# Graph layer with routed experts: half of x2 in each routed row, no scatter of x2, two loops of passes on POOL, rising degree, bounds in registers

## The chip, the cores and the metric

One core of one Trainium2 chip. The metric is the device time of one execution in microseconds (us). Engines: PE (TensorE), DVE (VectorE), ACT (ScalarE), POOL (GpSimd) and SP (SyncE, here for transfers only).

## The reference, cut to what matters

```python
xn = layernorm(x)                                  # 6250 x 256
x2 = x + gnn(xn, src, dst) + mix(xn)               # 200000 edges, sorted by dst
#   gnn: per edge a score q[dst].k[src] in 8 heads, softmax over the edges of dst,
#        sum of v[src] by it, times Wa, blended with xn by sigmoid(skip)
#   mix: per head k = v = layernorm over 32 channels; kv = k^T v / N; out = q kv + xn
x3 = layernorm(x2)
g = x3 @ Wg + bg; top 2 of 8 experts, softmax over the two
out = x2 + sum over the two of w_e * (gelu(x3 @ W1[e] + b1[e]) @ W2[e] + b2[e])
```

Each node so has one row x2 and two expert outputs that are added to it.

## The kernel before, in words

*Prologue* (to some 500 us). Nodes are ranked by degree: `ngr` is the number of groups of 8 edges (ceil(degree / 8), at most 9), ten columns `kind` count the nodes of each number, and `place` is a node's place in that order, highest degree first. DVE, PE and ACT project x into q, k and v in pairs of tiles; k and v go to the table `kvd`, q, x and xn by POOL's indirect scatters to `sqd` in sorted order. The first transfers of SP are small columns of `dst` (`sup_i`, `firstd`), on which POOL's first 50 gathers wait.

*Passes.* 49 tiles of 128 nodes in sorted order. Each tile takes as many groups as its highest degree needs (8 edges a node and group). A pass is four groups, k = 0 to 3. For each group POOL issues 8 indirect gathers of 128 rows of k and v (256 KB each) into `kv[k]`, DVE multiplies by q (`prod`), reduces (`ex`), shifts by a running maximum (`hneg`, `nmax`, `corr`), ACT takes exponentials, DVE weighs v (`wv`, two halves), PE sums the eight slots, DVE adds to `acc`. POOL may start on a `kv` buffer when its last weighing is done (`vb_ready`), so it can be some three groups ahead.

*Turns.* In each pass one turn of the second half runs between the groups, for a tile whose groups are all done: DVE `finish` (k = 0), PE and DVE `residual` (x2, late k = 2), ACT's root and `normalise` (x3, late k = 3), then in the next turn the gate (`choose`, `gate_rows`), `place_rows` (early k = 2: `rowi`, the rows of the table `routed_rows` that the node's two copies get) and POOL's `scatter_rows` at the head of the pass after. A routed row holds x3, the node number, the first expert, and two weights. `select` picks the expert with most waiting rows; SP loads 256 rows of it (`rxs`), the tags (`rtag`) and W1 and W2 (1 MB each); PE and ACT compute it; DVE's `weight_rows` writes `ryst`, and POOL adds it to `out` with two accumulating scatters (`add_rows`). The first experts are taken when the eighth tile is sorted in (`gate_tab`: tile number above 6.5, `WARM` = 8); until then the same work is done on rows of zeros, and the accumulating scatters go to 128 dump rows. Turns that are left after the last pass run one after another.

*x2.* `scatter_x2` on POOL writes x2 to `out` at k = 2, `x2_landed` waits for it at k = 3. DVE's `residual` reads the tile number and copies the node numbers to `nid` for it.

*POOL's order in a pass*: two scatters of routed rows, 8 gathers, landing waits, 8 gathers, x2 scatter, 8 gathers, first accumulating scatter, 8 gathers, second accumulating scatter. Ahead of each indirect transfer a register is written with its bound.

*Final tiles.* Rows not taken by a turn, 11 tiles of 256. All eight experts' weights are loaded by ACT's queue, two experts ahead. Tile f: PE hidden layer with `xst` (L972), transposes of the next tile's `xs` (L955), second layer (L981); ACT gelus and the copy of the transposes; DVE reads the tags (L1721 to L1725), then `yst` (L1729, L1731); POOL adds both halves to `out` (L400), each waited for, then `y_free`. `xs` has one buffer. SP's order is tags of f + 1, then rows of f + 2.

```python
                    dve.wait_ge(S["tag_in"], 16 * f + 16)
                    dve.wait_ge(S["y_free"], f + 1)
                    ...
                    dve.sem_inc(S["tag_free"], 1)
```

## Time and profile before

| | |
|---|---|
| runs | 3588.1, 3589.35, 3590.41 us; median 3589.35 |
| profiled execution | 3589.24 us; span 3587.5 us; mean granted clock 0.877 |
| busy share of the span | PE 74%, DVE 76%, ACT 32%, POOL 68% |
| instructions by engine | PE 10932, DVE 6483, ACT 2835, POOL 2372 |
| DMA | 714.53 MB, mean 199 GB/s |

The page of a profile gives busy time of each engine, the span in 40 slices, DMA queues, the chain that ended last, the costliest groups of instructions and the DMA issues. L391 is the line of the helper `gather`, L396 of `scatter`, L400 of `scatter_add`; their groups are told apart by the tiles. "Issue" as a releaser means that the engine waited for nothing that the profile shows. Register and branch instructions aren't counted as busy. PE at clock 1.00 is at 2.4 GHz, at 0.50 at 1.2 GHz.

### The profile page before, as it was taken

The page shows a single profiled execution, that of the slowest core. Times are in us where ns is not written, and L with a number is a line of the kernel's source. Part 1 is how long each engine was busy: PE and PEld are TensorE (multiplying, and loading weights), DVE is VectorE, ACT ScalarE, POOL GpSimd, SP SyncE. Part 2 cuts the span into 40 slices and gives each one's busy share as a digit, 9 for nine tenths or more (in the row PEclk, how much of TensorE's full clock was granted, in tenths as well). Part 3 has the DMA queues.
Part 4 walks back from the last instruction along what each step waited for, and adds up shares of the span by engine and source line. Part 5 has one row for each costly group of instructions (what it writes and reads, how often), then busy time and mean ns, then how long its engine had stood idle before and what let it go on. Part 6 is the DMA issues. An engine that isn't in the chain of part 4 may idle for free.

```text
span 3587.5 us, 57598 instructions
## 1 busy us (share of the span) xinstructions
PE 2669.9 (74%) x10932; PEld 2084.8 (58%) x10933; DVE 2720.0 (76%) x6483; ACT 1155.4 (32%) x2835; POOL 2448.6 (68%) x2372
## 2 busy tenths in 40 slices
PE   3446537787777877778777787777877878778698
PEld 2323326666666666666666666566666666666587
DVE  4665658888888888888888888888888888885311
ACT  1211113333333333333333333333333333333222
POOL 6567247777777777777777777777777777772112
PEclk9778858998988889989998899999988889888899
DMA  6264446777767777777777677777777777774553
GB/s 84 81 100 150 174 127 195 218 218 224 240 206 227 216 239 227 223 225 216 242 224 226 200 220 243 238 222 227 219 239 239 221 225 221 231 231 113 172 150 77
DMA packets 392923, 714.53 MB, mean 199 GB/s; under 512 B 97310, under 2 KB 246107, under 8 KB 392765
## 3 DMA queue, kind: packets, MB, share of 16 engines
q0 software_dynamic: 180672, 477.71, 46.2%
q1 hardware_dynamic: 200492, 217.62, 19.4%
q10 hardware_dynamic: 11728, 18.89, 1.6%
q8 instruction: 8, 0.13, 0.0%
q14 instruction: 23, 0.18, 0.0%
HBM read 690.36 MB, written 80.03 MB: 215 GB/s over the span
## 4 chain that ended last, share of the span: by engine, by line
issue 34%; DVE 24%; POOL 15%; DMA 11%; PE 8%; DVEq 7%; POOLq 1%; ACT 0%; SPq 0%; ACTq 0%
POOL kv L391 10%; DMA kv<-kv_table,idx 7%; DVE wv L1455 5%; DVE ex L1434 3%; DVEq L1469 3%; POOL rows L391 2%; PE ps_h L972 2%; DVE prod L1430 2%; PE ps_y L981 2%; POOL sorted_nodes L396 1%; DVE acc L1462 1%; PE ps_out L874 1%; DMA out<-ryst,rtok 1%; PE ps_hid L867 1%; DVE hneg L1440 1%
## 5 line engine op out<-in xcount | busy, mean ns | idle before, releaser
L391 POOL DMA_INDIRECT kv<-kv_table,idx x1760 | 1765.6, 1003 | 536.8 <-issue 517.5
L838 PE MATMUL ps_sum<-wv,ident 128*128 128x264 f32 x3536 | 1069.8, 468 | 564.0 <-DVE wv L1455 563.7
L838 PEld LDWEIGHTS ps_sum<-wv,ident 128*128 128x128 f32 x3536 | 809.1, 234 | 809.5 <-DVE wv L1455 637.1
L1430 DVE TENSOR_TENSOR prod<-kv,q_ps 128x2048 f32<-128x2048 f32 x220 | 502.8, 2285 | 116.2 <-DMA kv<-kv_table,idx 98.6
L1455 DVE TENSOR_TENSOR wv<-kv,soft_ps 128x1056 f32<-128x1056 f32 x442 | 550.3, 1245 | 0.0
L1434 DVE TENSOR_REDUCE ex<-prod 128x64 f32<-128x2048 f32 x220 | 501.9, 2282 | 15.0 <-DVE rmine L1546 13.1
L874 PE MATMUL ps_out<-rw,rhid 128*128 128x256 f32 x1936 | 459.5, 391 | 0.0
L867 PE MATMUL ps_hid<-rxst,rw 128*128 128x256 f32 x1920 | 439.7, 382 | 0.0
L874 PEld LDWEIGHTS ps_out<-rw,rhid 128*128 128x128 f32 x1936 | 364.4, 193 | 87.0 <-issue 40.5
L867 PEld LDWEIGHTS ps_hid<-rxst,rw 128*128 128x128 f32 x1920 | 360.4, 193 | 44.8
L1017 ACT COPY m_tab<-nmax 128x8 f32 x220 | 43.4, 197 | 825.5 <-DVE corr L1449 820.8
L400 POOL DMA_INDIRECT out<-ryst,rtok x122 | 197.1, 1616 | 140.1 <-DVE ryst L1538 72.2
L1070 ACT ACT_TABLE_LOAD x115 | 147.5, 1283 | 403.8 <-PE ps_hid L867 403.8
L1018 ACT ACT_TABLE_LOAD x165 | 211.7, 1283 | 0.8
L1070 ACT ACTIVATE rhid<-ps_hid,b 128x256 f32<-128x256 f32 x480 | 188.5, 474 | 21.5 <-PE ps_hid L867 15.3
L396 POOL DMA_INDIRECT routed_rows<-xrow,rowi x122 | 124.1, 1018 | 45.6 <-issue 45.6
L400 POOL DMA_INDIRECT out<-yst,slot_tok x22 | 34.2, 1554 | 165.5 <-DVE yst L1731 122.0
L1031 ACT COPY q_ps<-qst 128x256 f32<-128x256 f32 x221 | 85.5, 387 | 157.2 <-DVE prod L1430 157.2
L797 PE MATMUL ps_t<-ident,xn 128*128 128x128 f32 x100 | 24.2, 336 | 144.9 <-DVE xn L1219 143.6
L1061 ACT ACTIVATE rxst<-ps_hid 128x512 f32<-128x512 f32 x60 | 35.8, 597 | 283.5 <-PE ps_hid L892 283.5
L797 PEld LDWEIGHTS ps_t<-ident,xn 128*128 128x128 f32 x100 | 11.1, 156 | 162.6 <-DVE xn L1219 162.6
L872 PE MATMUL ps_out<-rb,ones 1*128 1x256 f32 x242 | 84.4, 428 | 24.8 <-DMA rb<-L_ffn_b 16.0
(366 smaller groups left out, 3542.4 us busy)
## 6 DMA issues: line engine op xcount, KB each, us to landing
rw<-L_ffn_W SPq DMA_DIRECT2D x122, 1024.0 KB, 8.4
qst<-sorted_rows SPq DMA_DIRECT2D x224, 128.0 KB, 7.8
kv<-kv_table,idx POOLq DMA_INDIRECT x1760, 3.6
w<-L_ffn_W ACTq DMA_DIRECT2D x16, 1024.0 KB, 8.4
fx<-sorted_rows SPq DMA_DIRECT2D x61, 256.0 KB, 3.6
rxs<-routed_rows SPq DMA_DIRECT2D x61, 256.0 KB
kv_table<-kvst SPq DMA_DIRECT2D x50, 256.0 KB
stg<-x SPq DMA_DIRECT2D x50, 128.0 KB, 2.2
```

Of the source, the lines that this page charges most:

```text
L391: pool.indirect_dma_start(out=dst_ap, out_offset=None, in_=table, in_offset=bass.IndirectOffsetOnAxis(ap=idx_ap, axis=0), bounds_check=bou ...
L396: pool.indirect_dma_start(out=table, out_offset=bass.IndirectOffsetOnAxis(ap=idx_ap, axis=0), in_=src_ap, in_offset=None, bounds_check=bou ...
L400: pool.indirect_dma_start(out=table, out_offset=bass.IndirectOffsetOnAxis(ap=idx_ap, axis=0), in_=src_ap, in_offset=None, bounds_check=bou ...
L838: ins = mm(ps_sum[k % 2][:, 0:SW], ident[:, :], wv[:, s * SW:(s + 1) * SW], start=(s == 0), stop=(s == SLOTS - 1))
L867: ins = mm(ps_hid[q % 2][:, h, :], rw1[:, c, c0:c0 + P], rxst[:, c, :], start=(c == 0), stop=(c == HALVES - 1), skip_group_check=True)
L874: ins = mm(ps_out[:, b * D:(b + 1) * D], rhid[:, c, b * P:(b + 1) * P], rw2[:, c, :], start=False, stop=(c == HC - 1))
L1018: ac(weight[k], ex[k][:, :], ACT.Exp)
L1070: ins = ac(rhid[:, c, :], ps_hid[q % 2][:, h, :], ACT.Gelu, bias=b1[:, bass.ds(e * HC + c, 1)])
L1430: return tt(prod[:, :].rearrange("p (s f) -> p s f", s=SLOTS), kv[k][:, :, 0:D], bcast(q, [P, SLOTS, D]), ALU.mult)
L1434: return red(ex[k][:, :], prod[:, :].rearrange("p (a d) -> p a d", d=DK), X, ALU.add)
L1455: return tt(wv[:, :].rearrange("p (s d h) -> p s d h", s=SLOTS, h=H)[:, sl], kv[k][:, sl, D:KVW].rearrange("p s (d h) -> p s d h", h=H), b ...
L1469: return dve.value_load(sched[0:1, bass.ds(entry, 1)], min_val=0, max_val=NT * GROUPS - 1)
```

## The change

- `out` is set to zero by one transfer on ACT's queue at the start. x2 is no longer scattered. Each of a node's two routed rows carries half the mean and half the deviation of x2, so that x3 times the one plus the other is x2 / 2, and that half is added to the row's expert output before the accumulating scatter: in the turns ACT makes `rhalf` (two operations in `slot1`), in the final tiles DVE makes `half`; both scalings of the output become one operation with a second tile. In the final tiles SP's load of the next rows waits for the halves of the tile before (`xs_half`), since both read `xs`.
- POOL's passes are two loops: `idle` passes without accumulating scatters, while no expert can have rows (to three turns after the eighth tile's), and `busy` ones with them.
- The order of nodes is lowest degree first; places without a node are last.
- q has two buffers instead of four.
- Bounds of indirect transfers are written to registers once.

```diff
-XW = D + 4
+XW = D + 6
+TAGS = XW - D
-        qst = [sb(att, f"qst{k}", [P, D]) for k in range(UNROLL)]
+        qst = [sb(att, f"qst{b}", [P, D]) for b in range(2)]
...
                 sp.wait_ge(S["r_h_ps"], 4 * j + 4)
+                sp.wait_ge(S["r_half"], j + 2)
                 sp.wait_ge(S["scattered"], 32 * j + 64)
                 load_first(row, e)
...
                     sp.wait_ge(S["tile_q"], UNROLL * i + k + 1)
-                    load_q(k, UNROLL * i + UNROLL + 2 + k)
+                    load_q(k % 2, UNROLL * i + 4 + k)
...
             def load_rows(f):
                 sp.wait_ge(S["xs_free"], f + 1)
+                sp.wait_ge(S["xs_half"], f + 1)
...
+            last_node = pool.to_reg(N - 1)
+            last_row = pool.to_reg(NP - 1)
...
-            def rows_landed(j):
+            def rows_landed(j, n):
                 pool_wait(pool, S["scattered"], 32 * j + 32)
                 pool.sem_inc(S["scat_free"], 1)
-                pool_wait(pool, S["r_added"], 32 * j + 32)
+                pool_wait(pool, S["r_added"], 32 * n + 32)
                 pool.sem_inc(S["r_y_free"], 1)
-            def scatter_x2(j):
-                pool_wait(pool, S["x2_ready"], j + 1)
-                scatter(pool, out, nid[:, 0:1], x2[:, :], N - 1, S["x2_out"])
-            def x2_landed(j):
-                pool_wait(pool, S["x2_out"], 16 * j + 16)
-                pool.sem_inc(S["x2_free"], 1)
+            def rows_landed_only(j):
+                pool_wait(pool, S["scattered"], 32 * j + 32)
+                pool.sem_inc(S["scat_free"], 1)
+                pool_wait(pool, S["r_y_ready"], 2 * j + 2)
+                pool.sem_inc(S["r_y_free"], 1)
...
+            idle = pool.value_load(counts[0:1, 3:4], min_val=1, max_val=PASSES)
+            busy = pool.value_load(counts[0:1, 4:5], min_val=1, max_val=PASSES)
+            with pool.Fori(0, idle) as i:
+                for k in range(UNROLL):
+                    if k == 0:
+                        scatter_rows(i)
+                    if k == 1:
+                        rows_landed_only(i)
...
+            with pool.Fori(0, busy) as n:
+                i = idle + n
+                for k in range(UNROLL):
+                    if k == 0:
+                        scatter_rows(i)
+                    if k == 1:
+                        rows_landed(i, n)
+                    if k == 3:
+                        add_rows(i, n, 0)
...
+                add_rows(i, n, 1)
...
+            act.wait_ge(S["ffn_const"], 5)
+            act.dma_start(out.rearrange("(t p) f -> p t f", p=P), bcast(zrows[:, 0:D].unsqueeze(1), [P, NT, D]))\
+                .then_inc(S["zone_out"], 16)
...
             def slot1(j):
+                act.wait_ge(S["r_tag_in"], 16 * j + 16)
+                act.wait_ge(S["r_xs_in"], 16 * j + 16)
+                act.wait_ge(S["r_y_ready"], 2 * j + 4)
+                for b in range(2):
+                    ins = ac(rhalf[:, b, :], rxs[:, b, :], ACT.Identity, bias=rtag[:, b, 4:5], scale=rtag[:, b, 5:6])
+                ins.then_inc(S["r_half"], 1)
                 gelus(j, (2, 3))
...
-            link(ts(ngr[:, :], ngr[:, :], float(KINDS - 1), None, ALU.min))
+            link(ts(ngr[:, :], ngr[:, :], float(KINDS - 2), None, ALU.min))
+            link(ts(end_f[:, :], node_f[:, :], float(N) - 0.5, float(KINDS - 1), ALU.is_gt, ALU.mult))
+            link(tt(ngr[:, :], ngr[:, :], end_f[:, :], ALU.max))
             for j in range(KINDS):
-                ins = ts(kind[:, j * NT:(j + 1) * NT], ngr[:, :], float(KINDS - 1 - j), None, ALU.is_equal)
+                ins = ts(kind[:, j * NT:(j + 1) * NT], ngr[:, :], float(j), None, ALU.is_equal)
...
+            link(ts(cnt_f[:, 3:4], turn_f[0:1, 1, WARM - 1:WARM], 3.0, None, ALU.add))
+            link(ts(cnt_f[:, 4:5], cnt_f[:, 0:1], -1.0, None, ALU.add))
+            link(tt(cnt_f[:, 3:4], cnt_f[:, 3:4], cnt_f[:, 4:5], ALU.min))
...
+                dve.wait_ge(S["r_half"], j + 1)
                 for b in pairs:
-                    ts(ryst[:, b, :], ps_out[:, b * D:(b + 1) * D], rmine[:, b, 1:2], None, ALU.mult).then_inc(S["r_y_ready"], 1)
+                    stt(ryst[:, b, :], ps_out[:, b * D:(b + 1) * D], rmine[:, b, 1:2], rhalf[:, b, :], ALU.mult, ALU.add)\
+                        .then_inc(S["r_y_ready"], 1)
...
+                ts(xrow[:, D + 4:D + 6], fmv[:, 0:3:2], 0.5, None, ALU.mult)
...
             def residual(j, ln):
-                r = dve.value_load(rho[0:1, bass.ds(j + 1, 1)], min_val=0, max_val=NT - 1)
-                dve.wait_ge(S["x2_free"], j + 1)
-                ln(v.tensor_copy(nid[:, :], nodes[:, bass.ds(r, 1)]))
                 dve.wait_ge(S["res_ps"], j + 1)
...
+                    dve.wait_ge(S["xs_in"], 16 * f + 16)
+                    for b in pairs:
+                        ts(half[:, b, :], xs[:, b, :], tag[:, b, 5:6], tag[:, b, 4:5], ALU.mult, ALU.add).then_inc(S["dve_half"], 1)
+                    dve.wait_ge(S["dve_half"], 2 * f + 2)
+                    dve.sem_inc(S["xs_half"], 1)
                     dve.sem_inc(S["tag_free"], 1)
```

## Rows read from the trace of the kernel before

**Rows 1.** Groups, the last of 1000:3000 us: busy, mean ns, idle before.

```profile
L391 POOL DMA_INDIRECT kv<-kv_table,idx x1760 | 1765.6, 1003 | 536.8 <-issue 517.5
L400 POOL DMA_INDIRECT out<-ryst,rtok x122 | 197.1, 1616 | 140.1 <-DVE ryst L1538 72.2
L400 POOL DMA_INDIRECT out<-yst,slot_tok x22 | 34.2, 1554 | 165.5 <-DVE yst L1731 122.0
...
L396 POOL DMA_INDIRECT out<-x,nid x40 | 42.3, 1058 | 12.2 <-issue 12.2
```

**Rows 2.** POOL in order of time, one pass. Start us, duration us, [idle before].

```profile
2018.96 1.02 POOL L396 DMA_INDIRECT out<-x,nid  x1 [0.30 <-issue]
...
2045.09 1.03 POOL L396 DMA_INDIRECT routed_rows<-xrow,rowi  x1 [0.30 <-issue]
...
2094.84 1.02 POOL L396 DMA_INDIRECT routed_rows<-xrow,rowi  x1 [0.30 <-issue]
```

**Rows 3.** DVE in order of time, the same pass.

```profile
2042.56 0.27 DVE L1572 TENSOR_SCALAR rowi<-rowf,dead 128x2 int32<-128x2 f32 x1 [0.16 <-DVE prow L1570]
...
2049.08 0.21 DVE L1449 TENSOR_TENSOR corr<-nmax,m_tab 128x8 f32<-128x8 f32 x1
...
2050.02 0.42 DVE L1579 TENSOR_TENSOR x<-ps_turn,fx 128x256 f32<-128x256 f32 x1
...
2065.20 2.29 DVE L1430 TENSOR_TENSOR prod<-kv,q_ps 128x2048 f32<-128x2048 f32 x1 [1.99 <-DMA kv<-kv_table,idx]
...
2093.05 0.23 DVE L1572 TENSOR_SCALAR rowi<-rowf,dead 128x2 int32<-128x2 f32 x1 [0.16 <-DVE prow L1570]
```

**Rows 4.** Waits of DVE, 1000 to 3000 us: us in total, times, longest.

```profile
DVE prod L1430 <- DMA kv<-kv_table,idx: 51.1, 36, 2.4
...
DVE prod L1430 <- issue: 3.4, 4, 0.9
```

**Rows 5.** POOL in order of time, turns behind the last pass.

```profile
3279.98 1.02 POOL L396 DMA_INDIRECT routed_rows<-xrow,rowi  x1 [0.31 <-issue]
...
3303.79 1.03 POOL L396 DMA_INDIRECT routed_rows<-xrow,rowi  x1 [0.30 <-issue]
```

**Rows 6.** All engines in order of time, one final tile.

```profile
3541.12 0.35 DVE L1731 TENSOR_SCALAR yst<-yst,mine 128x256 f32<-128x256 f32 x1
3542.36 1.55 POOL L400 DMA_INDIRECT out<-yst,slot_tok  x1 [7.27 <-DVE yst L1731]
...
3543.92 7.07 PE L972 MATMUL ps_h<-xst,w 128*128 128x256 f32 x32
...
3550.82 0.60 PE L955 MATMUL ps_x<-ident,xs 128*128 128x128 f32 x4
...
3551.09 0.21 DVE L1721 CAST slot_tok<-tag 128x1 int32<-128x1 f32 x2 [6.16 <-POOLq L757]
...
3551.68 0.16 DVE L1725 TENSOR_TENSOR mine<-mine,tag 128x2 f32<-128x2 f32 x1
3552.74 0.38 SPq L590 DMA_DIRECT2D tag<-routed_rows  x1
...
3558.17 7.07 PE L972 MATMUL ps_h<-xst,w 128*128 128x256 f32 x32
```

**Rows 7.** The tile xs: min/median/max.

```profile
L585 SPq MOVE xs<-routed_rows x13: 29/29/29, 3403.5 to 3568.3; - x13
...
DMA to landing us min/median/max: 2.6/5.5/7.4
```

**Rows 8.** PE in order of time, two groups of sums.

```profile
2033.94 3.83 PE L838 MATMUL ps_sum<-wv,ident 128*128 128x264 f32 x16 [3.40 <-DVE wv L1455]
...
2059.39 5.67 PE L838 MATMUL ps_sum<-wv,ident 128*128 128x264 f32 x16 [5.10 <-DVE wv L1455]
```

**Rows 9.** DMA queues and issues: packets, MB, share; KB each, us to landing.

```profile
q1 hardware_dynamic: 200492, 217.62, 19.4%
...
block_firsts<-dst SPq DMA_DIRECT2D x1, 6.5 KB, 11.4
```

More of the change, by code:

```diff
@@ L79 @@
 SPL = 10
-REL = 25
+REL = 24
 def bcast(ap, dims):
@@ L295, in build @@
         fst = sb(att, "fst", [P, 6])
[L296 removed]
+        fmv = sb(att, "fmv", [P, 3])
         frs = sb(att, "frs", [P, 1])
@@ L308, in build @@
         rowi = sb(att, "rowi", [P, 2], I32)
-        nid = sb(att, "nid", [P, 1], I32)
         back = sb(att, "back", [P, 8])
@@ L340, in build @@
         yst = sb(xp, "yst", [P, 2, D])
-        tag = sb(xp, "tag", [P, 2, 4])
+        tag = sb(xp, "tag", [P, 2, TAGS])
+        half = sb(xp, "half", [P, 2, D])
         mine = sb(xp, "mine", [P, 2, 3])
@@ L367, in build @@
         p_ready = [sem(f"p_ready{k}") for k in range(UNROLL)]
-        q_in = [sem(f"q_in{k}") for k in range(UNROLL)]
+        q_in = [sem(f"q_in{b}") for b in range(2)]
         w_of = [sem(f"w_of{b}") for b in range(2)]
@@ L517, in expert @@
                 return sp.value_load(sel_i[0:1, 1:2], min_val=0, max_val=NE - 1)
-            for k in range(UNROLL):
-                load_q(k, k + 2)
+            for b in range(2):
+                load_q(b, b + 2)
             load_tile(1)
@@ L565, in _ @@
                 sp.sem_inc(S["step"], 1)
-            for k in range(UNROLL):
-                sp.wait_ge(q_in[k], 16 * passes + 16)
+            for b in range(2):
+                sp.wait_ge(q_in[b], 32 * passes + 16)
                 sp.sem_inc(S["step"], 1)
@@ L715, in _ @@
             for b in range(2):
-                scatter_add(pool, out, rtok[b][:, 0:1], ryst[:, b, :], NP - 1, S["r_added"])
+                scatter_add(pool, out, rtok[b][:, 0:1], ryst[:, b, :], last_row, S["r_added"])
                 pool.wait_ge(S["r_added"], 16 * b + 16)
             passes = pool.value_load(counts[0:1, 0:1], min_val=1, max_val=PASSES)
-            with pool.Fori(0, passes) as i:
+            idle = pool.value_load(counts[0:1, 3:4], min_val=1, max_val=PASSES)
+            busy = pool.value_load(counts[0:1, 4:5], min_val=1, max_val=PASSES)
+            with pool.Fori(0, idle) as i:
                 for k in range(UNROLL):
@@ L754, in _ @@
                     pool_wait(pool, S["y_ready"], 2 * f + b + 1)
-                    scatter_add(pool, out, slot_tok[b][:, 0:1], yst[:, b, :], NP - 1, S["added"])
+                    scatter_add(pool, out, slot_tok[b][:, 0:1], yst[:, b, :], last_row, S["added"])
                     pool_wait(pool, S["added"], 32 * f + 16 * b + 16)
@@ L1082, in slot1 @@
             def slot1(j):
+                act.wait_ge(S["r_tag_in"], 16 * j + 16)
+                act.wait_ge(S["r_xs_in"], 16 * j + 16)
+                act.wait_ge(S["r_y_ready"], 2 * j + 4)
+                for b in range(2):
+                    ins = ac(rhalf[:, b, :], rxs[:, b, :], ACT.Identity, bias=rtag[:, b, 4:5], scale=rtag[:, b, 5:6])
+                ins.then_inc(S["r_half"], 1)
                 gelus(j, (2, 3))
@@ L1405, in _ @@
             v.memset(ryst[:, :, :], 0.0)
+            v.memset(rhalf[:, :, :], 0.0)
+            v.memset(fmv[:, :], 0.0)
             v.memset(sel_now[:, :], 0)
             v.memset(rowi[:, :], NOROW)
-            v.memset(nid[:, :], NOROW)
             v.memset(sel_i[:, 0:1], ZONE)
@@ L1420, in _ @@
             dve.sem_inc(S["x3_ready"], 1)
+            dve.sem_inc(S["r_half"], 1)
+            dve.sem_inc(S["r_y_ready"], 2)
             def column(tab, t, w):
@@ L1730, in _ @@
                         dve.wait_ge(S["y_used"], 2 * f + b + 3)
-                        ts(yst[:, b, :], yst[:, b, :], mine[:, b, 2:3], None, ALU.mult).then_inc(S["y_ready"], 1)
+                        stt(yst[:, b, :], yst[:, b, :], mine[:, b, 2:3], half[:, b, :], ALU.mult, ALU.add).then_inc(S["y_ready"], 1)
+            dve.sem_inc(S["xs_half"], 1)
 def kernel(**inputs):
```

97 lines of the change are left out of this document (50 added, 47 removed).

## The prediction

> **What bounds the kernel now.** I read the page for the shares, then by stage the groups, the order of time of each engine, and the waits. A pass of the main loop is 32 gathers, so 1760 gathers are 55 passes [rows 1]. In order of time POOL starts its next indirect transfer 0.30 us after the last one ends, whatever lies between, and one pass is 2094.84 - 2045.09 = 49.75 us [rows 2]. By its rows that is 32 x (1.003 + 0.30) + 2 x (1.02 + 0.30) for routed rows + 2 x (1.62 + 0.30) for accumulating scatters + one x2 scatter = 41.7 + 2.6 + 3.8 + 1.35 = 49.5. POOL is full: the pass is its queue. DVE is close behind. It idles before the first product of a pass, 51.1 us in 36 of some 40 passes, yet where no transfer is named that gap is already 3.4 / 4 = 0.85 us of its own reading of the schedule [rows 4]. The real wait is so 1.42 - 0.85 = 0.57 us, and DVE's own pass about 49.75 - 0.5 = 49.25 us. After the passes come turns of 3303.79 - 3279.98 = 23.8 us [rows 5], which PE, ScalarE and DVE set as one chain. Then follow 11 tiles (22 scatters of yst, [rows 1]) of 3558.17 - 3543.92 = 14.25 us, all of it PE [rows 6].
>
> **The parts, and their cost.**
>
> *x2 scatter gone.* POOL loses 1.058 + 0.30 = 1.36 us a pass [rows 1, 2]: 48.4. DVE loses the reading of the tile number and the copy into nid, which precede x2: between the correction's start (2049.08) and x2's (2050.02) lie 0.94 us [rows 3], of which some 0.15 stay, since the next small operation needs about that; so -0.8. It gains one two-column operation (0.1) for the halved mean and deviation; ryst's scaling becomes one that also adds a tile, at the same 256 columns, which I take at nothing. DVE's own pass becomes 49.25 - 0.7 = 48.55. There is a third loop: POOL's scatter of routed rows waits for rowi, the gathers of step 0 follow it, and their landing lets DVE go on to the next rowi. From scatter to product it is 2065.20 - 2045.09 = 20.1, from product to the end of the next rowi 2093.28 - 2065.20 = 28.1 [rows 2, 3]; over 54 passes the means are 19.6 and 28.2. To wake POOL takes 0.9 us (yst's end at 3541.47, its scatter at 3542.36 [rows 6]). That makes 48.7, 49.1 in the pass shown. Three limits within half a microsecond: I take 48.75, a gain of 1.0 a pass. At best (POOL's queue alone) it is 1.36, at worst 0.55, where the third loop is at its upper end.
>
> *No accumulating scatter in the idle passes.* From the reference's dst and the kernel's own formulas I work out the groups of each tile: before 7, 6 x3, 5 x19, 4 x22, 3 x4; after the same numbers in reverse, 220 groups and 55 passes either way. The seventh-index tile is done in turn 9 instead of 12, so 12 passes are idle and 43 busy. An idle pass frees POOL of another 3.8 us, but DVE at 48.55 and the third loop stand; it gains 1.2 instead of 1.0. Passes in all: 43 x 1.0 + 12 x 1.2 = **-57 us** (-30 to -77).
>
> *Rising degree.* The last tile is done in turn 56 instead of 57, so 59 turns instead of 60 and 4 behind the passes instead of 5: **-23.8 us**. In such a turn POOL's x2 scatter lay beside the chain, and ScalarE's two half operations fall in its wait for PE; nothing more.
>
> *Bounds in registers.* One register write ahead of each indirect transfer goes. Between two gathers stands one such write, and the idle time is 536.8 / 1760 = 0.305 us [rows 1]; between the last scatter_add of a pass and the next routed scatter stand the loop's branch, its additions, four waits and a write, and it is 0.30 too [rows 2]. POOL's sequencer does them under the running transfer, so **0**. The other bound is below. The Trainium skill, "DMA: Bandwidth & Descriptors", section Anatomy of one DMA, puts dispatch by the sequencer at about 50 ns; an estimate by it, were each write of that size and uncovered, is 36 x 0.05 = 1.8 us off POOL's pass. The trace's constant 0.30 speaks against it, and DVE's own pass would stop the gain anyway.
>
> *ScalarE's halves in a pass.* Two operations of 256 columns before the second gelus, where ScalarE waits for PE; the waits behind it (SP's for r_half) end before the scatter that SP waits for too. SP's q loads have two buffers instead of four, and still two steps of 12 us lead. 0; were that cover gone, one late q load would hold DVE some us a pass.
>
> *Zeroing out.* 6.55 MB by ScalarE's queue from 4 us on. At queue q1's rate (217.62 MB in 19.4% of 3587.5 us, 313 GB/s [rows 9]) it is 21 us of all DMA engines. The first link of the chain is block_firsts, 11.4 us to landing [rows 9], and behind it POOL's gathers. Beside 1 KB packets I give it **+4 us** (0, if the engines have room; +21, if all of it is served first).
>
> *The final tiles.* Here the change adds a wait. SP may load tile f+1's rows into xs only after xs_half, and DVE makes half(f) after it has waited for y_free, that is, after both scatters of tile f-1 have landed. PE's order in tile f is hidden(f), transposes of xs(f+1), then second(f): everything behind those transposes waits for that load. Count from hidden(f)'s start, 3543.9 [rows 6]: once POOL's second scatter has landed DVE gets y_free and copies slot_tok at 3551.09, the last tag operation ends at 3551.84; two halves at 0.35 to 0.4 each (the row of yst's scaling) make 3552.6; SP starts a transfer 0.9 us after its release, as the tag row shows (3552.74 - 3551.84), 3553.5; landing takes 2.6 to 7.4, median 5.5 [rows 7]. The longer ones stood beside a weight load that is over by then, so I take 2.7: 3556.2, PE goes on at 3556.3 instead of 3550.8. That is 5.5 us. In the tiles where a weight load stretches the scatters y_free comes up to 1.9 us later (offsets 7.4 to 9.3, mean 8.2 over ten tiles, of which one is shown); with that 6.2 on average. Then the clock: in the loop 16 matmuls of PE take 3.83 us after 3.4 us of idle and 5.67 after 5.1 [rows 8]; over all 55 groups with 4.5 to 5.5 us of idle the mean is 6.15, of which this is one. So an idle PE comes back at 1.2 GHz for a while and loses 2.3, and I take 2.5 at 6.2 us. 8.7 us a tile. Tile 0 is spared (nothing to wait for in y_free, and rows(1) need be there only 10 us later), ten tiles pay: **+87 us** (10 x (5.5 + 1.4) = +69 to 10 x (8.5 + 3.0) = +115). The Trainium skill, "TensorE: Matmul & The Clock Gate", section HAM oscillation, says that a PE that waits for a transfer in each tile starts each tile at the low clock; by it all ten lose, and without it the stage would cost 62.
>
> Sum: 3589.24 (the profiled execution, 1.7 us over its span and 0.1 below the median of the runs) - 57 - 24 + 87 + 4 = **3599 us**.
>
> **Rivals.**
> - *PE keeps its clock over the stall.* Place: second(f) in the ten tiles; price 2.5 us each. The stage decides the sign from (57 + 24 - 4) / 10 = 7.7 us a tile on; at 6.2 the sum is 3574, faster. For it: some 16-matmul groups after 3.4 us of idle run at full clock [rows 8]. Against: none after 4.5 us did. A landing and y_free at their lowest would lead to the same side.
> - *The rows come in time.* If half(f) were not behind the scatters of tile f-1, the stage stays at 14.25 a tile, and 3589 - 57 - 24 + 4 = 3512. The order in the code is against it.
> - *The passes gain half.* DVE's own pass or the third loop holds at 49.2: -30 instead of -57, 3626. For it: a third of the passes show only the 0.85 us before their first product, so DVE is nearly the bound already.
> - *Register writes count.* A register move on SP's queue lasts 29 ns [rows 7]; were POOL's writes of that size and uncovered (36 a pass), POOL's pass is 47.3, but DVE's stays 48.55 and the third loop is 0.3 shorter: 0.2 more a pass, 3588, no change.
>
> **Chances.** Forecast 0.50 (its own range 3584 to 3615), clock kept or short stall 0.20, rows in time 0.05, half the gain or a dearer start 0.18, register writes 0.07. About 0.2%, 7 us, is what a measurement here can tell from no change. Faster is the second and third case and a little of the first; same is the fourth rival and the lower part of the forecast. 0.26, 0.22, 0.52. Range 3560 to 3645.
>
> **What would show it.** Right: a PE gap of 5 to 8 us before the transposes in ten tiles, released by the load of xs, period 22 to 23.5; passes of 48.5 to 49; four turns of 23.8; POOL's gap still 0.30; POOL waiting for rowi in idle passes. Wrong: gaps of 0.27 or less, a stage that stays at 14.25, passes under 48.3 or above 49.3, a first scatter of routed rows over 10 us later than now.

## The result, and the profile after

The changed kernel takes 3610.72 us (median of five runs, 3603.37 to 3613.54), the kernel before 3589.35 (3587.64 to 3590.41): ratio 1.0055, 95% interval 1.0041 to 1.007. It is slower by 21 us, where 3599 was forecast, 10 us slower. The sign came out, and so did the main mechanism, the wait in the final tiles; the terms of the start, the passes and the tiles had the wrong size, the start's by some 13 us in the trace.

The page of the changed kernel: its head, groups (busy us, mean ns | idle before), and DMA issues (KB each, median us to landing).

```profile
span 3611.3 us, 54571 instructions
...
L393 POOL DMA_INDIRECT kv<-kv_table,idx x1760 | 1763.0, 1002 | 536.8 <-issue 531.6
...
L402 POOL DMA_INDIRECT out<-ryst,rtok x96 | 155.5, 1620 | 157.1 <-DVE ryst L1575 104.1
...
L402 POOL DMA_INDIRECT out<-yst,slot_tok x22 | 34.3, 1561 | 247.9 <-DVE yst L1773 158.8
L398 POOL DMA_INDIRECT routed_rows<-xrow,rowi x120 | 122.1, 1017 | 94.2 <-DVE rowi L1611 53.1
...
out<-zrows ACTq DMA_DIRECT2D x1, 6400.0 KB, 55.1
```

Against [rows 1]: the 1760 gathers stand as they were, with the same idle time of 536.8 us before them (0.305 us each); 96 adds of ryst are left of 122; POOL now waits for rowi; and before the 22 adds of yst it is idle for 247.9 us instead of 165.5. The last row is new: zeroing out lands 55.1 us after its issue.

With POOL's and DVE's rows of the whole run in order of time, the 23.8 us between the two spans can be laid out stage by stage:

| stage | before | after | difference | forecast |
|---|---|---|---|---|
| start to the first scatter of routed rows | 501.5 | 518.6 | +17.1 | +4 |
| 55 passes | 2737.7 | 2683.9 | -53.9 | -57 |
| end of the passes and the tail turns | 136.1 | 114.1 | -22.0 | -23.8 |
| last routed scatter to the first add of yst | 53.0 | 56.5 | +3.5 | 0 |
| ten tile periods | 142.5 | 221.8 | +79.3 | +87 |
| last add of yst to the end | 16.6 | 16.4 | -0.2 | 0 |
| sum | | | +23.8 | +10 |

Each column is one execution, the changed kernel's one near the upper end of its five. Some stages scatter between executions. In five traces with just this start (this one and experiments 1, 5, 9 and 10) the first scatter comes at 513.4 to 519.2 us, 516.5 on average. The old start gives 501.5 in the kernel before and 504.2 in experiment 7; with the zeroing spread it is 506.7 and 506.2 (experiments 2 and 8). The step from the last pass into the tail (40.7 us before, 43.1 in this trace) is 39.8 to 43.1 in the traces of experiments 1, 2, 3, 5, 8, 9 and 10, with the same tail.

**The final tiles.** All engines in order of time in one tile of the changed kernel.

```profile
3397.29 7.07 PE L989 MATMUL ps_h<-xst,w 128*128 128x256 f32 x32
...
3400.56 1.56 POOL L402 DMA_INDIRECT out<-yst,slot_tok  x1 [3.19 <-DMA out<-yst,slot_tok]
...
3404.57 0.21 DVE L1758 CAST slot_tok<-tag 128x1 int32<-128x1 f32 x2 [6.13 <-POOLq L774]
...
3405.35 0.73 DVE L1765 TENSOR_SCALAR half<-xs,tag 128x256 f32<-128x256 f32 x2
3407.03 0.37 SPq L588 DMA_DIRECT2D xs<-routed_rows  x1
...
3409.78 1.12 PE L972 MATMUL ps_x<-ident,xs 128*128 128x128 f32 x4 [5.41 <-DMA xs<-routed_rows]
3410.69 8.43 PE L998 MATMUL ps_y<-w,hid 128*128 128x256 f32 x32
3418.95 2.32 PE L989 MATMUL ps_h<-xst,w 128*128 128x256 f32 x10
```

Read it as the chain that the forecast described against [rows 6]: the second scatter of the last tile, issued at 3400.56, lands; slot_tok at 3404.57; half until 3406.08; the load of xs is issued at 3407.03; and PE, done with hidden(f) at 3404.37, stands idle for 5.41 us. Then the transposes take 1.12 instead of 0.60 us and second(f) 8.43 instead of 7.07: TensorE is at its lower clock of 1.2 GHz for a while. In some tiles second(f) takes 9.57. The ten periods alternate, 22.76 and 21.65, mean 22.18 against 14.25. The waits of PE in this stage (us in total, times, longest) say how much of the 7.93 us a tile is stall:

```profile
PE ps_x L972 <- DMA xs<-routed_rows: 54.6, 10, 6.1
```

5.46 us a tile. The other 2.47 stand in the transposes and second(f) at the lower clock; that the idle time is what takes the clock away is asked in experiment 9.

**The start.** POOL's waits before the first scatter of routed rows, the kernel before and then the changed one:

```profile
POOL sorted_rows L396 <- DVE stg L1247: 53.5, 9, 14.9
...
POOL kv L669 <- DVEq L1399: 28.6, 1, 28.6
POOL rows L391 <- DVE block_i L1264: 18.3, 1, 18.3
```

```profile
POOL sorted_rows L398 <- DVE stg L1273: 58.6, 12, 15.7
POOL rows L393 <- DVE block_i L1290: 32.3, 1, 32.3
POOL kv L678 <- DVEq L1432: 30.8, 1, 30.8
```

One wait alone grew by 14 us (by 9 to 14 in the five traces with this start): the one for block_i, which DVE makes from the rows of the first 50 gathers. These were issued as early as before (the first at 16.5 us against 16.3) but landed late. What all 16 DMA engines did meanwhile, in stretches of 20 us (busy us of PE, its weight loads, DVE, ACT and POOL, then PE's clock and, as the last two numbers, the DMA engines' share and GB/s; before, then after):

```profile
0.00:20.00 20.00, 0.00 (x0) 0.01 (x1) 3.00 (x11) 1.30 (x2) 7.31 (x29) 1.00 0.49 67
20.00:40.00 20.00, 5.43 (x32) 5.27 (x32) 4.02 (x13) 0.20 (x1) 15.26 (x16) 1.00 0.85 77
```

```profile
0.00:20.00 20.00, 0.00 (x0) 0.01 (x1) 3.00 (x11) 1.30 (x2) 7.07 (x29) 1.00 0.93 164
20.00:40.00 20.00, 0.00 (x0) 0.00 (x0) 0.00 (x0) 0.00 (x0) 15.43 (x16) 1.00 1.09 222
```

The engines were already 85% busy from 20 to 40 us, with small packets at only 77 GB/s. With the zeroes they are full, and PE, DVE and ACT do nothing for 20 us. The Trainium skill, "DMA: Bandwidth & Descriptors", section Issuing engines are not separate DMA queues, says that transfers of all issuing engines end on the same 16 DMA engines and interleave there; by that rule ScalarE's queue shields POOL's gathers from nothing, and the trace agrees, with 1.09 and the 14 us of block_i.

**The passes.** POOL's waits from 1110 to 3210 us, where every pass has its adds:

```profile
DVE prod L1466 <- DMA kv<-kv_table,idx: 61.3, 41, 2.6
...
POOL out L402 <- DVE ryst L1575: 27.2, 29, 1.9
```

A pass went from 49.78 to 48.80 us. POOL now also waits for ryst ahead of its first add: over the 43 adds the gap there is 0.84 us on average, before it was 0.36 over 55. One busy pass of the changed kernel shows the order:

```profile
1820.71 0.87 DVE L1575 SCALAR_TENSOR_TENSOR ryst<-ps_out,rmine,rhalf 128x256 f32<-128x256 f32 x2
1822.06 1.62 POOL L402 DMA_INDIRECT out<-ryst,rtok  x1 [0.36 <-issue]
...
1834.66 0.23 DVE L1611 TENSOR_SCALAR rowi<-rowf,dead 128x2 int32<-128x2 f32 x1 [0.16 <-DVE prow L1609]
1836.40 1.02 POOL L398 DMA_INDIRECT routed_rows<-xrow,rowi  x1 [0.30 <-issue]
```

The first add starts 0.48 us after the end of ryst in 40 of the 43 busy passes (1.48 in the other three), where before it was anything from 0.53 to 1.77: POOL is now paced by ryst in all of them. Its scatter of routed rows comes 1.5 us or more after rowi's end, against 0.99 in the idle passes, so it does not wait for rowi there. Whether the new wait costs anything is asked below.

### The profile page after: what moved, and what is told of

The parts are those of the page before. It is cut to its first block, busy times and chain, and to the rows that moved or that the text cites. A ratio compares the mean times of both kernels' runs of the same rounds, so it can differ in the third digit from the quotient of the medians.

```text
span 3611.3 us, 54571 instructions
## 1 busy us (share of the span) xinstructions
PE 2669.9 (74%) x10836; PEld 2080.3 (58%) x10837; DVE 2702.4 (75%) x6461; ACT 1205.5 (33%) x2936; POOL 2339.3 (65%) x2284
## 4 chain that ended last, share of the span: by engine, by line
POOL 35%; issue 25%; DVE 14%; DMA 13%; PE 6%; DVEq 4%; SPq 1%; POOLq 1%; ACT 0%; ACTq 0%
POOL kv L393 26%; DMA kv<-kv_table,idx 6%; POOL routed_rows L398 3%; POOL out L402 2%; DMA out<-yst,slot_tok 2%; DVE wv L1491 2%; DVE ex L1470 2%; DVEq L1505 2%; PE ps_y L998 2%; POOL rows L393 1%; POOL sorted_nodes L398 1%; DMA xs<-routed_rows 1%; PE ps_out L891 1%; PE ps_kv L821 1%; DMA row_pointers<-start_i 1%
## 5 line engine op out<-in xcount | busy, mean ns | idle before, releaser
L393 POOL DMA_INDIRECT kv<-kv_table,idx x1760 | 1763.0, 1002 | 536.8 <-issue 531.6
L855 PE MATMUL ps_sum<-wv,ident 128*128 128x264 f32 x3536 | 1047.3, 460 | 521.4 <-DVE wv L1491 521.4
L855 PEld LDWEIGHTS ps_sum<-wv,ident 128*128 128x128 f32 x3536 | 793.5, 229 | 759.9 <-DVE wv L1491 593.8
L891 PEld LDWEIGHTS ps_out<-rw,rhid 128*128 128x128 f32 x1904 | 358.7, 193 | 85.6 <-issue 39.8
L402 POOL DMA_INDIRECT out<-ryst,rtok x96 | 155.5, 1620 | 157.1 <-DVE ryst L1575 104.1
L402 POOL DMA_INDIRECT out<-yst,slot_tok x22 | 34.3, 1561 | 247.9 <-DVE yst L1773 158.8
L1771 DVE TENSOR_TENSOR yst<-ps_y,b2b 128x256 f32<-128x256 f32 x22 | 9.3, 424 | 142.6 <-PE ps_y L998 142.6
L821 PE MATMUL ps_kv<-wkv,xnt 128*128 128x512 f32 x200 | 106.7, 661 | 0.0
## 6 DMA issues: line engine op xcount, KB each, us to landing
out<-zrows ACTq DMA_DIRECT2D x1, 6400.0 KB, 55.1
```

Source lines behind the costliest of these rows:

```text
L393: pool.indirect_dma_start(out=dst_ap, out_offset=None, in_=table, in_offset=bass.IndirectOffsetOnAxis(ap=idx_ap, axis=0), bounds_check=bou ...
L402: pool.indirect_dma_start(out=table, out_offset=bass.IndirectOffsetOnAxis(ap=idx_ap, axis=0), in_=src_ap, in_offset=None, bounds_check=bou ...
L821: ins = mm(ps_kv[:, b, :], xnt[:, b, c, :], wkv[:, c, :], start=(c == 0), stop=(c == HALVES - 1))
L855: ins = mm(ps_sum[k % 2][:, 0:SW], ident[:, :], wv[:, s * SW:(s + 1) * SW], start=(s == 0), stop=(s == SLOTS - 1))
L891: ins = mm(ps_out[:, b * D:(b + 1) * D], rhid[:, c, b * P:(b + 1) * P], rw2[:, c, :], start=False, stop=(c == HC - 1))
```

## The experiments

The theory after these traces: the final tiles lose 7.9 us each to the wait behind y_free, 5.5 as a stall and 2.5 as clock; the start loses 12 or more to the zeroing; the passes are held by the longest of three limits. Each rival is that the time goes by another way than the named one. All ratios are against the kernel before, timed on the same chip; the changed kernel's own is 1.0055, from its one timing, on another occasion than the experiments.

**1. Halves ahead of the wait.** In the final tiles, DVE:

```
                     dve.wait_ge(S["tag_in"], 16 * f + 16)
+                    dve.wait_ge(S["xs_in"], 16 * f + 16)
+                    for b in pairs: ts(half[:, b, :], xs[:, b, :], ...)   # moved up from behind y_free
+                    dve.sem_inc(S["xs_half"], 1)
                     dve.wait_ge(S["y_free"], f + 1)
 ...
+                    dve.wait_ge(S["y_ready"], 2 * f + 2)                   # at the tile's end
```

> The changed kernel with one edit in the final tiles: DVE makes half(f) as soon as the rows and tags of tile f are there, ahead of its wait for the landed scatters of tile f-1 (it waits for its own last use of half instead). Theory A, the added wait is the whole loss of this stage: half(f) is ready at about the time PE starts hidden(f), xs(f+1) lands 3 to 5 us before PE wants it, the period goes from 22.2 back to 14.25 us in ten tiles, and the time falls by 79 us, from 3611 to 3532. Rival B, the stage is slower for something else too (the pair of DVE operations on yst and half lengthens the chain ps_y, yst, scatter, or the loads of xs beside the scatters are slow): the period ends between 15 and 20 us and the time between 3540 and 3590. Rival C, the loads of xs are late whatever releases them: no change, 3611.

Measured: 3536.91 us, ratio 0.9856 (0.9841 to 0.9871). The wait is the loss: with it gone the kernel is 1.4% faster than before. The periods are 14.25 to 15.45, mean 14.84, so theory A holds but for 0.6 us a tile. Its estimate of when half is ready was wrong:

```profile
3401.90 0.49 DVE L1773 SCALAR_TENSOR_TENSOR yst<-yst,mine,half 128x256 f32<-128x256 f32 x1
...
3404.09 0.73 DVE L1758 TENSOR_SCALAR half<-xs,tag 128x256 f32<-128x256 f32 x2 [1.71 <-issue]
...
3405.78 0.37 SPq L588 DMA_DIRECT2D xs<-routed_rows  x1
...
3408.64 0.66 PE L972 MATMUL ps_x<-ident,xs 128*128 128x128 f32 x4 [0.33 <-DMA xs<-routed_rows]
```

Between the last use of half and the next half lie 1.71 us here in which DVE waits for nothing that the trace shows; so xs lands 0.33 us late, not 3 us early. Over the ten tiles this gap is 1.7 to 2.0 us in seven and 0.5 to 0.6 in three. DVE's code is one loop for each of the eight experts with two reads of the schedule (`value_load`) ahead of it, so that eleven tiles have seven changes of expert. The count fits: the long gap would be the step from one expert's loop to the next, the short one the turn of a loop. No run separates the reads from the loop's end.

**2. The zeroing spread.**

```
-            act.dma_start(out.rearrange(...), bcast(zrows..., [P, NT, D])).then_inc(S["zone_out"], 16)
 ...
                 with act.Fori(lo, hi) as i:
+                    act.dma_start(out[bass.ds(i * (2 * P), 2 * P), :]..., bcast(zrows..., [P, 2, D])).then_inc(S["zone_out"], 16)
```

> The changed kernel with one edit: out is not zeroed by one transfer of 6.4 MB at the start but by 25 transfers of 256 KB, one at the start of each pair of tiles in ScalarE's projection loop. Theory A, the one large transfer stands in front of the weight loads and of the gathers' packets in the first 70 us (first scatter of routed rows 17 us later than before): the first scatter comes at 501 to 504 us instead of 518.6, the time falls by 14 to 17 us to 3594 to 3597. Rival B, the 17 us are not the zeroing but the rest of the prologue (more DVE work for the schedule, other order of tiles): first scatter stays at 515 to 519, 3608 to 3611. Rival C, the small transfers hold up the projection loop's own loads and stores instead: first scatter at 508 to 519.

Measured: 3599.29 us, ratio 1.0031 (1.0019 to 1.0043). This is between theory A (3594 to 3597, first scatter at 501 to 504) and rivals B and C. The first scatter of routed rows comes at 506.7 us, 11.9 less than in the changed kernel's trace; against the five traces with that start it is 7 to 12, some 10 on average, and the ratios differ by 8.6 us. So most of the start's loss is the zeroing, and not all. In this run POOL's waits are

```profile
POOL sorted_rows L398 <- DVE stg L1273: 58.3, 11, 15.6
POOL kv L678 <- DVEq L1432: 30.9, 1, 30.9
...
POOL rows L393 <- DVE block_i L1290: 18.9, 1, 18.9
```

block_i is back at 18.9, and the two others stay where the changed kernel has them. What remains is 5.2 us against this trace of the kernel before, and 2 to 5 over the pairs of traces. It stands behind waits for DVE, which has more to do there (the end nodes' kind among others). That these operations are the cause is argued from the waits; no run takes them out, and the wait for sorted_rows alone moves nearly as much between traces of one start (53.5 us in the kernel before, 57.1 in experiment 7).

**3. Immediate bounds.** `last_node = pool.to_reg(N - 1)` and its five siblings become plain numbers.

> The changed kernel with the bounds of the indirect transfers as immediates again, nothing else. Theory A, POOL's sequencer writes the bound under the transfer that runs: the gap between two gathers stays 0.30 us, the pass 48.8, no change (3605 to 3617). Rival B, the register write counts where POOL is the bound (43 busy passes of 35 writes at some 29 ns): gap 0.33, pass 49.8 in busy passes, 3650.

Measured: 3615.44 us, ratio 1.0076 (1.0062 to 1.009). The gap between gathers is 0.305 us as ever, so rival B is out. One row does move: where POOL wakes from a wait for rowi, its scatter starts 0.99 us after rowi's end with registers and 1.04 with immediates (11 idle passes in each trace; one pair of each, the changed kernel first).

```profile
660.29 0.23 DVE L1611 TENSOR_SCALAR rowi<-rowf,dead 128x2 int32<-128x2 f32 x1 [0.16 <-DVE prow L1609]
...
661.51 1.02 POOL L398 DMA_INDIRECT routed_rows<-xrow,rowi  x1 [4.30 <-DVE rowi L1611]
```

```profile
659.26 0.23 DVE L1611 TENSOR_SCALAR rowi<-rowf,dead 128x2 int32<-128x2 f32 x1 [0.16 <-DVE prow L1609]
...
660.53 1.02 POOL L398 DMA_INDIRECT routed_rows<-xrow,rowi  x1 [4.06 <-issue]
```

The difference of the ratios, 0.0021, is at the edge of what these runs can tell; experiment 12 takes it up.

**4. Falling degree.**

```
-            link(ts(ngr, ngr, float(KINDS - 2), None, ALU.min))      # and the two lines for end nodes
+            link(ts(ngr, ngr, float(KINDS - 1), None, ALU.min))
-                ... float(j), None, ALU.is_equal
+                ... float(KINDS - 1 - j), None, ALU.is_equal
```

> The changed kernel with falling degree again (the tiles with most edges first), nothing else. Theory A: the last tile ends in turn 57 instead of 56, one tail turn of 23.5 us more, while 15 idle passes instead of 12 give 0.2 us each: 3611 + 23 = 3634. Rival B: the order of the tiles does nothing (the turn is hidden elsewhere): 3608 to 3614. Rival C: the final table has other tiles and the final stage changes by whole tiles of 22 us: 3612 or 3656.

Measured: 3632.44 us, ratio 1.0122 (1.0107 to 1.0138), 22 us more; the tail has four turns of 23.6 to 24.0 instead of three, and 15 idle passes. Theory A, by the time and by the count of turns; rising degree is worth one tail turn.

**5. Twenty-two extra matmuls.**

```
             def turn(f, warm=0):
+                for _w in range(warm):
+                    mm(ps_x[:, 0, :], ident[:, :], xst[:, 0, :], start=True, stop=True)
                 pe.wait_ge(S["xs_in"], 16 * f + 16)
```

> The changed kernel, with 22 matmuls of 128x256 more that nobody reads, put in front of PE's wait for xs(f+1) in each final tile: PE is busy for some 4.9 of the 5.4 us of its stall, and the wait itself stays. Theory A, the other 2.5 us of the 7.9 us a tile are TensorE's clock, which falls in the stall and comes back late: the granted clock of the stage rises from 0.84 to over 0.95, second(f) takes 7.07 us instead of 8.43, the period goes from 22.2 to 19.7 us, the time falls by 25 us to 3586 to 3590. Rival B, the clock is lost for another reason (power, or the weights' loads): period stays at 22.2 and the time at 3611. Rival C, the extra matmuls delay the real ones: period above 22.5, over 3615.

Measured: 3629.58 us, ratio 1.0122 (1.0106 to 1.0138): rival C, as the extra matmuls cost twice what I had counted. The rows of PE in order of time:

```profile
3423.75 7.07 PE L991 MATMUL ps_h<-xst,w 128*128 128x256 f32 x32
3430.65 9.66 PE L970 MATMUL ps_x<-xst,ident 128*128 128x256 f32 x44
3440.15 0.60 PE L974 MATMUL ps_x<-ident,xs 128*128 128x128 f32 x4
```

Each float32 matmul of the code is two records, so that the 22 took 9.66 us, 4.2 more than the stall. The granted clock was 1.00 all the same, and the real matmuls ran at 7.07 and 0.60. The Trainium skill, "FP8 and Floating Point Precision", section TensorE Precision Notes, says that a true float32 matmul goes through the array four times; an estimate by it, with one of the 256 columns taken each cycle, is 4 x 256 / 2.4 GHz = 0.43 us, and 9.66 / 22 = 0.44 agrees.

**9. Eleven of them.** The same edit with 11.

> As the run with 22 extra matmuls, with 11. A 128x256 float32 matmul turned out to be two records of 0.22 us, so that 22 of them took 9.66 us and not 4.9, more than the stall; 11 take 4.8 of the stall's 5.4 us. Theory A, 2.5 us of a tile are the clock that falls in the stall: clock near 1.0, second(f) 7.07 us, xs still lands some 5.4 us after hidden(f), period 19.6 to 19.9 us, time 3611 - 24 = 3586 to 3590. Rival B, keeping PE busy makes xs land later, or the clock falls all the same: period 21 or more, 3600 to 3611.

Measured: 3594.59 us, ratio 1.001 (1.0 to 1.002), 16 us less than the changed kernel. A window of 110 us in this stage, the changed kernel and then this one (PE's busy us first; then the granted clock, DMA share, GB/s at the end):

```profile
3395.00:3505.00 110.00, 82.91 (x340) 70.32 (x339) 15.71 (x60) 19.75 (x45) 15.60 (x10) 0.84 0.34 84
```

```profile
3395.00:3505.00 110.00, 105.09 (x494) 91.24 (x495) 18.01 (x64) 20.35 (x46) 17.15 (x11) 1.00 0.39 103
```

And PE of this kernel in order of time:

```profile
3430.02 4.91 PE L970 MATMUL ps_x<-xst,ident 128*128 128x256 f32 x22
3435.61 0.66 PE L974 MATMUL ps_x<-ident,xs 128*128 128x128 f32 x4 [0.68 <-DMA xs<-routed_rows]
3436.11 7.07 PE L1000 MATMUL ps_y<-w,hid 128*128 128x256 f32 x32
```

xs still comes as late (12.4 to 12.9 us after hidden(f)'s start in nine of ten tiles, 12.2 to 12.6 in the changed kernel), yet the period is 19.97 instead of 22.18: 2.2 us a tile return through the clock alone. Ten periods make 22 us; the timed median shows 16. This settles the first rival of the prediction: an idle PE does lose its clock here. The Trainium skill, "TensorE: Matmul & The Clock Gate", section HAM oscillation, states just this for a loop that waits for a transfer in each tile; the trace agrees, 0.84 with the idle time and 1.00 without.

**6. Routed scatters amid step 0.** The two scatters go behind the fourth gather of step 0, in all passes.

> The changed kernel with POOL's two scatters of routed rows issued after the first four of the eight gathers of step 0 in a pass, not ahead of them; nothing else. Theory A, in the idle passes the loop rowi, scatter, gathers of step 0, product, rowi sets 48.6 to 48.8 us, while in the busy ones POOL's queue does (48.35 at best): an idle pass falls to DVE's own, 48.2 to 48.4, a busy one stays at 48.8 to 48.9, the time falls by 3 to 6 us (3605 to 3608). Rival B, the third loop is also what makes busy passes longer than 48.35: they fall to 48.4, and the time to 3588. Rival C, the later scatter delays the next expert's rows and PE: passes over 49, time 3615 to 3640.

Measured: 3606.74 us, ratio 1.005 (1.0036 to 1.0064). Two opposite effects. From 560 to 1100 us (idle passes) the waits of DVE are, in the changed kernel and here:

```profile
DVE prod L1466 <- DMA kv<-kv_table,idx: 14.6, 11, 1.9
```

```profile
DVE prod L1466 <- issue: 9.8, 11, 0.9
```

Here DVE waits for no gather: only its own 0.89 us of reading the schedule are left before the first product, and the pass is 48.29 us on average, ten of eleven within 0.04 of 48.26. This is DVE's own pass. With the loop rowi, scatter, gathers, product the same passes take 48.83. So that loop, not DVE, bounds the idle passes. The busy ones do not gain though rowi is now there 6.7 us ahead of its scatter: they take 49.11 us against 48.86, where traces with the same loop as the changed kernel reach 49.00, and POOL's wait for ryst has grown, from 0.54 to 0.87 us a pass over its 0.30. Theory A's first half holds; its second doesn't quite, and rival B is out.

**7. The kernel before, with the x2 scatter taken out,** and with it DVE's read of the tile number and copy. The output lacks x2 in it.

```
-                        scatter_x2(i)
-                        x2_landed(i)
 ...
-                ln(v.tensor_copy(nid[:, :], nodes[:, bass.ds(r, 1)]))
```

> The kernel before, with the scatter of x2 and DVE's copy of the node numbers left out, so that the output lacks x2; everything else as it was, scatter_adds in every pass, falling degree, immediate bounds, 14.25 us a final tile. Theory A, all of the passes' gain comes from this one part, 0.9 to 1.0 us a pass in 55 passes: 3589 - 50 to 55 = 3534 to 3539. Rival B, half of the gain or more came from the idle passes and the order of the tiles: 3555 to 3565. Rival C, DVE's own pass or the third loop holds without the idle passes too, and a pass falls by 0.5: 3560.

Measured: 3543.56 us, ratio 0.9882 (0.9867 to 0.9898), -42 us by the ratio; in its trace a pass is 48.87 us, 49.9 less for all 55. By the trace this is theory A's lower end; the time of 3544 lies some 5 us above its range. So x2's part carries nearly all of the passes' 53.9; how it splits between POOL's scatter and DVE's two operations no run shows. The idle passes bring 4 us at most (2687.8 us for all passes here, 2683.9 there), most of it in the first of them (45.8 us there); the next eleven take as long as busy ones (48.83 and 48.86, from product to product).

**10. The first add amid step 3.** Takes the new wait for ryst away.

```
-                    if k == 3: add_rows(i, n, 0)
                     for s in range(SLOTS):
+                        if k == 3 and s == SLOTS // 2: add_rows(i, n, 0)
```

> The changed kernel with POOL's first scatter_add of a busy pass issued after four of the eight gathers of step 3 instead of ahead of them; nothing else. In the trace POOL now waits there for ryst, 0.54 us a pass on average over its 0.30 (in the kernel before 0.06), and 48.35 + 0.54 is the mean of the busy passes. Theory A, this wait is what keeps them over 48.35: it goes, busy passes fall to 48.4 to 48.5, 43 x 0.4 = 17 us, 3592 to 3597. Rival B, the wait only takes up slack: the passes are long because the gathers of step 0 land late (DVE waits for them), and stay at 48.8 to 48.9, 3608 to 3613. Rival C, the second scatter_add now waits for the landing of the first (3.9 us against 5.2 of gathers) or the next rows come later: over 49.

Measured: 3610.34 us, ratio 1.006 (1.0047 to 1.0074). Rival B, clearly: no change. The wait is gone from every pass (0.31 before each add), and stands elsewhere:

```profile
2017.82 1.63 POOL L402 DMA_INDIRECT out<-ryst,rtok  x1 [0.30 <-issue]
...
2025.01 1.62 POOL L402 DMA_INDIRECT out<-ryst,rtok  x1 [0.30 <-issue]
2027.38 1.02 POOL L398 DMA_INDIRECT routed_rows<-xrow,rowi  x1 [0.74 <-issue]
```

POOL is now idle for 0.76 us on average before the routed scatter (0.31 before), which starts 0.97 us after rowi's end: it waits for rowi. In this run the busy passes are bound by the third loop, 0.97 + 19.58 (scatter to product) + 28.30 (product to rowi) = 48.85. In the changed kernel it is another one of the same length, through ryst: the scatter comes 1.5 us after rowi. So the wait for ryst only took up what POOL would else have waited for rowi. One thing is left open. The scatter now comes half a microsecond sooner after rowi, yet the product follows the last gather of step 0 by 7.75 us instead of 7.31, so that nearly all of the gain is lost there; the traces give no cause, and no run takes both waits out of the busy passes.

**8. Halves at the tile's end, and the zeroing spread.**

```
+            make_half(0)                          # waits tag_in, xs_in; half; xs_half
             ...
                         stt(yst[:, b, :], ..., half[:, b, :], ALU.mult, ALU.add).then_inc(S["y_ready"], 1)
+                    dve.wait_ge(S["y_ready"], 2 * f + 2)
+                    make_half(f + 1)
```

> The changed kernel with two edits: out zeroed by 25 transfers as before in the projection loop, and half(f+1) made by DVE at the end of tile f, behind its last use of half, instead of at the start of tile f+1 (where DVE lost 1.7 us at its loop's end and xs landed 0.3 us too late). Theory A: the load of xs starts 1.7 us earlier than in the first experiment and is in time, so the period is 14.25 us in all ten tiles; with the zeroing's 12 us: 3536 - 6 - 8 to 12, 3518 to 3523. Rival B, the landing of xs is slow beside the scatters (over 4 us): the period stays at 14.6 to 15.4 and the time is 3525 to 3530.

Measured: 3519.12 us, ratio 0.9813 (0.9799 to 0.9826). Theory A: half follows yst by 0.33 us instead of 1.71 in the tile shown (0.2 to 0.9 in all), and PE waits for xs in one tile only, for 0.1 us; all but two periods are 14.25 or 14.26. The time is inside the range.

```profile
3400.23 0.49 DVE L1778 SCALAR_TENSOR_TENSOR yst<-yst,mine,half 128x256 f32<-128x256 f32 x1
3401.05 0.73 DVE L1753 TENSOR_SCALAR half<-xs,tag 128x256 f32<-128x256 f32 x2 [0.33 <-DMA tag<-routed_rows]
3402.73 0.37 SPq L588 DMA_DIRECT2D xs<-routed_rows  x1
...
3406.48 0.60 PE L972 MATMUL ps_x<-ident,xs 128*128 128x128 f32 x4
```

**11. All four edits** (8, the scatters amid step 0 in the idle passes only, and 10).

> The changed kernel with all that helped: half(f+1) at the end of tile f, out zeroed by 25 transfers, the scatters of routed rows amid the gathers of step 0 in the idle passes only, the first scatter_add amid the gathers of step 3 in the busy ones. Theory A, the gains add: 3519 (the second and third edit's run) - 12 x 0.55 - 43 x 0.4 = 3495 to 3500. Rival B, the last two edits of the passes give nothing since DVE, the gathers' landing and POOL stand within 0.1 us of each other: 3515 to 3520.

Measured: 3510.44 us, ratio 0.9779 (0.9766 to 0.9792), the best kernel: 2.2% faster than before and 2.7% faster than the changed one. The idle passes gain (48.35 from product to product), the busy ones stay at 48.89; the time lies between A and B.

**12. The same with immediates.**

> The same kernel with the bounds as immediates, so that it stands against the run before it on one chip. Theory A, a register write under a running transfer is free, and only where POOL wakes from a wait is it on the path (0.05 us): 0 to 3 us more, not to be told from none. Rival B, with POOL as the bound of the busy passes each write counts (35 x 0.03): 1 us a pass, 40 us more.

Measured: 3519.97 us, ratio 0.9807 (0.9795 to 0.982). The intervals of 11 and 12 don't overlap: this kernel is 0.28% slower, some 10 us, more than theory A's 3, and the bounds are the only edit between the two. That is two builds timed once each. The two profiled runs stand only 2 us apart in span (3511.9 and 3513.9), as the first of 12 was its fastest run and that of 11 its slowest; 0.05 us at a wake-up in 55 passes makes 3 us. Their passes differ by 0.04 us on average (48.78 and 48.82, product to product), the eleven idle ones by less than 0.1, while the mean pass moves by 0.1 between traces that share one loop. Where the rest goes these traces don't show, and it stays open.

## Why the prediction was right or wrong

- **Final tiles, +87: right in mechanism, 8 us too high.** Stall and clock came as worked out from [rows 6 to 8]. The clock term, 2.5 us, measured 2.47 by difference and 2.2 by experiment 9. The stall term, 6.2 us, measured 5.46: I had added 0.7 for tiles in which a weight load stretches the scatters. In the kernel before, slot_tok is done 7.4 to 9.3 us after hidden(f)'s start, 8.2 on average; in the changed kernel it is 7.2 to 8.1, 7.5 on average. The 0.7 is what fell away. Experiments 1 and 8 show that the wait is all of it.
- **Zeroing out, +4: the step that failed most.** It measured 11.9 us in experiment 2, some 10 over all traces (7 to 13). A first scatter of routed rows over 10 us later than before was one of the forecast's own signs of being wrong, and it came (17.1 in this trace). Two things were wrong in it. I looked at the first link, block_firsts, which indeed loses nothing (the gathers start at 16.5 us, against 16.3), and not at the landing of the gathers behind it, where 14 us went. And I sized it by one queue's rate over the whole run; in the stretch in question the engines were already 85% busy at 77 GB/s, so there was little room. The upper bound of 21 held.
- **DVE's additions at the start: missing in the sum.** Another 2 to 5 us that the forecast didn't have (5.2 in the trace of experiment 2). I had costed the change's edits in the passes and not those that run once. That they are the cause is argued, not shown.
- **Passes, -57: measured -53.9**, and the 48.75 us a pass came as 48.80. Of the three limits the third loop binds in the idle passes (experiment 6), at 48.8, 0.1 above the sum of its terms. In the busy ones a wait binds that the forecast had not named, POOL's for ryst; without it the third loop does, at the same length (experiment 10). That both are so near 48.8 is luck for the number. POOL's queue reaches 48.35 in its best passes, where I had 48.4; and DVE's own pass is 48.26 and not 48.55. So the idle passes' extra 0.2 us was wrong: they are bound by the same loop and give nothing, except in the first.
- **Rising degree, -23.8: right.** The tail's turns are 71.0 us instead of 95.3, and experiment 4 gives 22. The step from the last pass into the tail took 2.4 more in this trace and the way to the first final tile 3.5 more than before. No run was made for them, but both are at the top of what the other traces show: the step into the tail is down to 39.8 in experiment 3, and the way to the first tile is shorter by 2.6 in experiments 2, 3 and 10. So most of these 6 us is the scatter of one execution.
- **Registers, 0: right for the path between gathers, wrong in all.** The gap stays 0.305, but the write is on the path where POOL wakes (0.05 us), and experiment 12 puts the whole at some 10 us of gain, of which the traces explain 3 at most. The fourth rival had its sign but not its mechanism.
- **ScalarE's halves and q's two buffers, 0: nothing in the traces speaks against it.** In the idle passes of experiment 6 the first product of a pass waits for nothing but DVE itself.

In sum the terms missed by +13 (the start), +3 (passes), +5 (tail and the way to the first tile) and -8 (tiles): 14 us between the +10 forecast and the +24 of the two profiles. The tiles, 8 cheaper than forecast, hid part of what the start was short of; that the forecast lay within 12 us of the time is partly luck.

## What to carry to other kernels

When a consumer is added to a buffer that is reloaded, place it by the moment at which its inputs are there and not where its result is used: half needed nothing from the landed scatters, and moving it ahead of the wait is worth 2% here. Price a transfer that has no consumer nearby (zeroes, a prefetch) by the DMA engines' share and GB/s in its own stretch, and look at every landing in that stretch. And before a wait is removed, ask which loop would take its place: POOL's wait for ryst was real, and taking it away gained nothing, since rowi came next. Before a difference of some microseconds in one stage is explained, look at that stage in every other trace that shares its code: the start alone moves by 6 us.

## What the runs showed of the hardware

- A PE that idles 5.4 us in every 22 loses another 2.2 to 2.5 us to its clock; filling the idle time with 11 matmuls that nobody reads gives that back (granted clock 0.84 to 1.00) though the wait stays. It gave 16 us where taking the wait away (experiment 1) gave 71, both by the ratios.
- A float32 matmul of 128x256 costs 0.44 us at full clock (9.66 us for 22) and shows as two records of 0.22.
- A transfer of 6.4 MB of zeroes took 55.1 us to land beside small packets, some 120 GB/s.
- An indirect transfer's bound kept in a register instead of written for each saved 0.05 us at each wake-up of POOL; the timed runs of that edit differ by 0.28%, the larger part of which no row explains.
- On DVE 1.7 to 2.0 us lie between two operations that need nothing from outside in seven of ten tiles, and 0.5 to 0.6 in the other three (experiment 1): as many long gaps as the code has steps from one expert's loop, with its two reads of the schedule, to the next.
- The same start of this kernel took between 513.4 and 519.2 us in five traces.
